# Moving the next sequence's second front ahead of the turned norm in a state-space stage

## What was changed

After the front of chunk 0, TensorE goes straight on to the front of chunk 1 of the next sequence, and only then waits for the norm's rows and transposes them. ScalarE's work for that chunk is cut in two: the token copy stands ahead of the norm's first guess, the two exponentials behind the guess and ahead of the `ynT` copies. VectorE's and GpSimd's programs are as they were. This happens at the seven turns that have a next sequence.

```diff
 # ScalarE
-                def chunk(s, c):
+                def tokens(s, c):
                     b = c % 2
                     if c >= 2:
                         act.wait_ge(y_ready, s * TILES + c - 1)
                     act.wait_ge(tok_done, s * TILES + c + 1)
                     nc.scalar.copy(tok[:, b, :], p_t[:, 0:384]).then_inc(tok_ready, 1)
+
+                def decay_exponentials(s, c):
+                    b = c % 2
                     act.wait_ge(sums_done, s * TILES + c + 1)
                     nc.scalar.activation(decays[:, b, :], p_small[:, 0:3 * H], ACT.Exp).then_inc(decays_ready, 1)
                     act.wait_ge(seg_done, s * TILES + c + 1)
                     nc.scalar.activation(seg[:, b, :, :], p_seg[:, :].rearrange("p (h i) -> p h i", i=P), ACT.Exp).then_inc(seg_ready, 1)
+
+                def chunk(s, c):
+                    tokens(s, c)
+                    decay_exponentials(s, c)
...
                         prepare(s + 1)
+                        tokens(s + 1, 1)
                     gnorm.first_guess(act, s)
+                    if more:
+                        decay_exponentials(s + 1, 1)
                     for n in range(2):
                         act.wait_ge(ynT_done, s * 2 + n + 1)
...
-                    if more:
-                        chunk(s + 1, 1)
 # TensorE
                         front(s + 1, 0)
+                        front(s + 1, 1)
                         pe.wait_ge(zs_ready, (s + 2) * 2)
                     pe.wait_ge(gnorm.rows_ready, s + 1)
                     for n in range(2):
                         transpose_tiles(nc, pe, p_yn[n], lambda t: yn[:, t, n * P:(n + 1) * P], w("ident")).then_inc(ynT_done, 1)
-                    if more:
-                        front(s + 1, 1)
                     pe.wait_ge(ynT_ready, (s + 1) * 2)
```

## The computation

```python
xn = x * rsqrt(mean(x * x) + EPS) * norm_w
z, xBC, dt = split(xn @ in_proj_w)
xBC = silu(conv4(xBC) + conv_b)              # causal, 4 taps
xs, Bm, Cm = split(xBC)
dt = softplus(dt + dt_bias);  A = -exp(A_log)
y = _ssd(xs * dt, dt * A, Bm, Cm) + D * xs   # chunked scan with a carried state
y = y * silu(z)
y = y * rsqrt(mean(y * y) + EPS) * gnorm_w   # the gated norm
return x + y @ out_proj_w
```

## The kernel as it stood

| what | value |
|---|---|
| median of 3 runs | 3313.5 us (3310.45 to 3317.43) |
| profiled execution, its own time | 3312.3 us |
| its span | 3310.6 us |
| TensorE busy | 2614.9 us, 79% |
| VectorE busy | 2210.8 us, 67% |
| ScalarE busy | 1536.8 us, 46% |
| segment matmuls of this stage, line 2645, first and last start | 2244.4 and 2599.2 us |

### Its profile

How to read it: one execution, slowest core, us unless ns; L and a number is a source line. 1 busy time by engine, 2 the same in 40 slices (tenths; PEclk the granted TensorE clock), 3 DMA queues, 4 the chain that set the end, 5 groups by cost and what they waited for, 6 DMA issues and landing times. The chain is left out here.

```text
span 3310.6 us, 58134 instructions
## 1 busy us (share of the span) xinstructions
PE 2614.9 (79%) x19328; PEld 1541.2 (47%) x19328; DVE 2210.8 (67%) x6730; ACT 1536.8 (46%) x2717; POOL 848.0 (26%) x1276
## 2 busy tenths in 40 slices
PE   5885878777588999996788869957676568887896
PEld 2332555555463444443233347836565423333684
DVE  4345756666776676666887846656677678885664
ACT  2432443332344555552566646634343236665663
POOL 0002000000000000001666446243322246654633
PEclk9897889999698999998898969976677679987898
DMA  4002000000000000001333203310000033330333
GB/s 184 0 0 73 0 0 1 0 0 0 0 0 1 0 0 0 0 0 39 78 78 69 50 16 103 83 51 1 0 0 0 10 75 71 78 78 4 96 90 88
DMA packets 114983, 117.43 MB, mean 35 GB/s; under 512 B 15409, under 2 KB 103985, under 8 KB 112689
## 3 DMA queue, kind: packets, MB, share of 16 engines
q1 hardware_dynamic: 104880, 96.78, 11.2%
q0 software_dynamic: 8192, 16.79, 1.8%
q10 hardware_dynamic: 1728, 1.57, 0.2%
HBM read 60.82 MB, written 53.74 MB: 35 GB/s over the span
## 5 line engine op out<-in xcount | busy, mean ns | idle before, releaser
L1360 DVE CUSTOM_DVE_ANT_0 bank<-bank,late 128x512 f32<-128x512 f32 (+3 forms) x1024 | 472.3, 523 | 105.1 <-PE bank L1719 102.5
L1563 ACT ACTIVATE attn_weights<-bank 128x512 f32<-128x512 f32 (+1 forms) x768 | 362.9, 524 | 183.3 <-PE bank L1760 180.0
L1451 POOL TENSOR_SCALAR attn_xr<-x,attn_outer_mean_var,attn_outer_rstd 128x128 f32<-128x128 f32 x64 | 50.6, 793 | 1124.4 <-DVE attn_outer_rstd L295 1124.4
L1484 POOL TENSOR_SCALAR_AFFINE_SELECT attn_weights<-attn_weights 128x256 f32<-128x256 f32 x512 | 202.0, 407 | 297.2 <-ACT attn_weights L1563 293.1
L1760 PE MATMUL bank<-attn_stack 50*128 50x512 bf16 (+3 forms) x1024 | 184.6, 327 | 73.2 <-ACT attn_weights L1563 44.1
L1128 ACT ACTIVATE taylor_weights<-bank,consts 128x1024 f32<-128x1024 f32 (+1 forms) x192 | 176.3, 969 | 111.7 <-PE bank L1188 111.7
L1785 PE MATMUL bank<-attn_weights,attn_vals 128*32 128x512 f32 (+3 forms) x2048 | 210.8, 512 | 3.1 <-DVE attn_turned L1352 3.1
L1065 DVE SCALAR_TENSOR_TENSOR taylor_weights<-taylor_weights,early 128x1024 f32<-128x1024 f32 (+1 forms) x192 | 191.9, 1042 | 6.3 <-ACT taylor_weights L1128 2.5
L1078 DVE RECIPROCAL taylor_den<-taylor_den 128x512 f32<-128x512 f32 x32 | 107.3, 3353 | 124.5 <-ACT taylor_den L1134 124.5
L2097 DVE TENSOR_TENSOR moe_prod<-bank,moe_gate 128x384 f32<-128x384 f32 x184 | 102.6, 558 | 126.8 <-ACT moe_gate L2200 123.6
L1719 PE MATMUL bank<-attn_stack 48*128 48x512 bf16 (+3 forms) x1024 | 149.0, 329 | 26.4 <-DVE attn_biggest L1360 19.9
(11 more groups left out here) (448 smaller groups left out, 6031.3 us busy)
## 6 DMA issues: line engine op xcount, KB each, us to landing
moe_xin<-slot_rows_in SPq DMA_DIRECT2D x184, 64.0 KB
slot_rows_out<-moe_result SPq DMA_DIRECT2D x184, 64.0 KB
attn_scratch<-attn_parts SPq DMA_DIRECT2D x60, 192.0 KB
attn_stack<-attn_scratch SPq DMA_DIRECT2D x28, 384.0 KB
attn_stack<-attn_scratch SPq DMA_DIRECT2D x36, 288.0 KB
attn_scratch<-attn_parts SPq DMA_DIRECT2D x60, 128.0 KB
attn_stack<-attn_max_rows SPq DMA_DIRECT2D x256, 2.0 KB
slot_rows_in<-zero SPq DMA_DIRECT2D x2, 1984.0 KB, 14.9
```

The costliest lines, as they stand in the source:

```text
L1360: last = nc.vector.tensor_tensor_reduce(rows[:, e, c:c + n], rows[:, e, c:c + n], w("attn_future")[:, 512 - n:512], -1.0, 3e38, ALU.add, A ...
L1484: last = nc.gpsimd.affine_select(own, own, [[0, 2], [1, P]], ALU.is_ge, 0.0, base=0, channel_multiplier=-1)
L1563: nc.scalar.activation(weights[:, p % SLOTS, e, FLAT[u]:FLAT[u] + USED[u]], p_score[:, e, 0:USED[u]], ACT.Exp, scale=SCALE).then_inc(weigh ...
```

## On the chip

Change in run time: -0.32%.

The changed kernel takes 3301.65 us (median of 22 runs) against 3311.47 us before (22 runs): a ratio of 0.9968, 95% interval 0.9960 to 0.9975, so 8 to 13 us faster. The profiled execution's own time is 3295.2 us, its span 3293.4 us. Busy times hardly moved (TensorE 2616.9, VectorE 2210.0, ScalarE 1535.0 us): the change took out waiting, not work.

What follows compares the result with a forecast made beforehand. VectorE was taken to set the pace at the seven turns, its wait then moving to TensorE's output matmuls. A gain of 2 us a turn, 7 x 2 = 14 us, gave 3299 us, range 3288 to 3309.

Steps and rivals of the forecast that it cites:

- The main cause: At the seven turns between sequences, output matmuls start 2.9 us earlier because TensorE's second front leaves the chain before them.
- VectorE's wait moved: At each turn, VectorE's 4.45 us idle before the second chunk moves to the output matmuls; it does not vanish.
- The clock term: TensorE's clock at each turn: output wholly at 1.2 GHz gains 1.3 us, clock lifted before the transposes nearly 4; taken 2.
- The feared loss: 1.2 GHz from output through next sequence's first channel product doubles some 2.8 us of chain, making 3322 us; slower: chance 0.06.

Runs made afterwards that it cites:

- the second profiles: The kernel before and the changed kernel each run once more, unaltered, for another profile: their state-space stages took 372.8 and 360.4 us.

## Review

### Why the prediction was right, and which term was off

The forecast was 3299 us (3288 to 3309), 14 us gained; measured were 3301.65 us against 3311.47 us, in that range and on that side, with 9.8 us gained (8 to 13).

**The main cause, as said.** TensorE's output matmuls end each turn, the stretch from VectorE's first product of the next sequence's chunk 0 to its second addition to x. Moving TensorE's second front from between the norm's transposes and the output to a place ahead of the transposes let the output start 2.81 instead of 5.68 us after the transposes. Moving TensorE's front alone, with ScalarE's order left as it was, gave the whole effect: a turn of 14.24 us, as a mean of seven, against 14.25 with the full change and 16.45 before. The prediction put this start 2.9 us earlier; measured were 2.87.

**VectorE's wait moved, as said.** VectorE's waits for the token copy and for seg shrank from 60.4 to 14.5 us in the stage, but a wait for the output of 28.8 us, about 4.1 us in each of seven turns, came in. Removing the 4.45 us wait was not what paid: with TensorE's part alone VectorE still waited 3.30 us for the copy, and the turn was no longer. The 47.5 us that the prediction read for this wait are 18 waits; the seven of 4.45 us make some 31 us of them.

**The clock term was the right mechanism with the wrong mixture.** The prediction put 2 us a turn between two cases: 1.3 us if the output ran wholly at 1.2 GHz, nearly 4 us if the joined fronts lifted the clock before the transposes. It was the low case in all seven turns. The output took 3.74 to 3.79 us each time, 3.78 on average against 2.52 before, which costs 1.26 of the 2.87 us and leaves 1.6. In four turns the joined fronts did run at 2.4 GHz (granted clock 1.00), but TensorE then idled 3.6 to 3.9 us until the norm's rows came, and the clock fell within that; in the other three it was at 0.50 in the fronts already. The idle stretch there is not new: it was 6.3 to 6.9 us before, with the same 1.94 us for the transposes. New is that no front follows the transposes any more; before, transposes, front and output ran without a gap, and the clock rose within the output (in one turn the granted clock was 0.50 up to 2495 us and 1.00 from 2496 us, with an output from 2494.55 to 2496.88 us). The Trainium skill, "TensorE: Matmul & The Clock Gate", part "The HAM clock gate", says that the array runs at 1.2 or 2.4 GHz according to how busy it has recently been; the trace agrees, with a granted clock of 1.00 in the fronts of one turn and, after 3.91 us of idle, 0.50 in its output.

**A term the prediction did not have.** The turn shrank by 16.45 - 14.25 = 2.2 us, 0.6 more than that. The front of chunk 0 got shorter too: from its first product to the norm's first statistics VectorE took 2.93 or 2.94 us in six of the seven turns before (2.35 in the other) and 2.11 to 2.26 us in all seven after. TensorE worked at a higher clock there, 0.81 to 1.00 granted in the 2 us up to that product against 0.50 to 0.52 in the same six turns, and seg, for which VectorE had waited 0.85 to 0.90 us, came at most 0.19 us late. Why the clock was up at that point was not isolated, and the change does not always bring it: in the second profiles one turn of the kernel before took 2.11 us there and one of the changed kernel 2.93. So the clock cost 1.26 us where the prediction had left 0.9 for it, from 2.9 to 2 us, and an unforeseen 0.6 us came in; that the sum was near 2 us a turn all the same is luck.

**The feared loss came in part.** The prediction's way to a slower kernel was a clock that stays low through the output, the turned rows, the first back step and the first channel product of the next sequence. In the first, third and fifth turn it was up again as the output ended, and the turned rows took 0.60 to 0.68 us (0.60 before). In the second, fourth and sixth it stayed low: the turned rows took 1.06 us, the first back matmuls of the second turn 1.06 instead of 0.60, and only the channel product ran at full speed again (1.08 us, as before). There VectorE came to its next chunk 0 about 1 us later, 32.2 to 32.3 us after the second addition instead of 31.2 (31.0 to 31.8 before), and of the 15.4 us of seven turns 14.3 us were left in the stage. The size of the feared case was a little off in its own terms: 2.8 us lost and 1.3 gained in seven turns add 10.5 us to 3313.5, which is 3324 and not 3322 us.

With eight extra matmuls keeping TensorE busy before the transposes, the output fell to 2.05 us, the turn to 13.17 us and the time to 3288.2 us, against 3316.6 us for the kernel before on that chip (ratio 0.9923): the part of the gain that the clock had taken was really on the path, even though the extra work delayed the transposes by about 1.3 us.

### What to carry to other kernels

When a wait is taken away, look for the next event that the same engine needs: here 45.9 us of waits went and 26.1 us came back at once in the wait for the output, so the start of the output, not the length of the old wait, gave the gain. Before work is moved out of a chain on TensorE, see what clock the rest of the chain will run at: the moved front had also kept the array busy, and the output without it in between took 3.78 instead of 2.52 us. Try the parts of a two-engine change one by one; TensorE's three lines had the whole effect.

### What was not expected of the hardware

Extra, useless matmuls made this single-core kernel faster: with them the changed kernel's stage took 349.4 instead of 360.7 us, and the unchanged order's stage 367.8 instead of 372.8 to 375.0 us. In the unchanged order the effect went with the idle time left over: after 1.75 and 2.39 us of it the transposes took 1.06 us, after 3.28 to 3.43 us they took 1.84 to 1.94 us. Idle time alone does not tell it: in three turns of the changed kernel the transposes took 1.94 us after only 2.79 us of idle, because the clock had already fallen to 1.2 GHz in the fronts.

In both profiles of the changed kernel, and with TensorE's part alone, the clock of the second front alternated from turn to turn between 2.4 and 1.2 GHz, though every turn runs the same instructions.
